# High and low parts of the probabilities summed in PSUM: three 256-column products per chunk in place of one of 512 and one of 256

## The chip, the cores and the metric

One Trainium2 chip; the kernel runs as one launch on all 8 of its cores, four on each of two dies. The metric is the device time of the slowest core in microseconds (us), as the median of several runs. Each core works alone: it has the context of one of the two batch rows and 32 of that row's 128 tokens.

## The reference

A decoder layer with cross-attention, a state-space block and a mixture of experts follow one another; the change touches the cross-attention alone. Cut to that:

```python
q = (layernorm(x) @ Wq)              # 16 heads of 128
k, v = ctx @ Wk, ctx @ Wv            # 8 key/value heads of 128, each used by 2 query heads
attn = softmax(q @ k.T / sqrt(128))  # over 2048 context rows, masked
x = x + (attn @ v) @ Wo
x = x + ssm_block(layernorm(x))
x = x + moe(layernorm(x))
```

## The kernel before

The weights of keys and values are moved to the other side of each product, so that a core multiplies with the context itself: scores are `(q Wk^T) ctx^T`, and the attention's sum is `probs @ ctx`, which is then multiplied by Wv and Wo. The 16 query heads are 16 units (`NU`), two units with one key/value head are a stage `s` (8 stages, the last is `LAST` = 7). The context has 16 chunks (`ST`) of 128 rows.

To keep float32 accuracy with TensorE's one-instruction float32r products, each operand is split into a high part (rounded to float32r) and a low part (the rest), and three of the four products are summed. For the attention's sum, `pt[s % 2][:, t]` holds, for chunk `t`, 512 columns: the high parts of unit 0 and unit 1 (128 tokens each), then the low parts of unit 0 and unit 1. The context's high part is `ctx_hi[:, t]`, its low part `ctx_lo[:, t]`; both are 128x128 stationary operands.

- `context_high(s, t, heads)` (L463) multiplies `ctx_hi[:, t]` with all 512 columns. The result lies in a PSUM bank of 512 columns: columns 0 to 255 collect the high parts of the probabilities, columns 256 to 511 the low parts. The argument `heads` picks one unit or both.
- `context_low(s, t)` (L469) multiplies `ctx_lo[:, t]` with the 256 columns of high parts and adds them into columns 0 to 255. At the last chunk it signals `pv`.
- `take_outT(s)` on VectorE (L1021) waits for `pv`, adds the two halves of the bank with a reduction over 512 columns into `outT` (256 columns) and signals `pv_read`. ScalarE and GpSimd then split `outT` again (`high_outT`, `low_outT`), and TensorE projects it (`project_v`, `project_out`: L399 to L401).

Stages 0 to 6 run these products as `sums`, 16 chunks of one high and one low product each, placed by hand between the scores (`bank_scores`, L436 to L440) and the transposes of the probabilities (`turn_probs`, L450) of the stage that follows. Stage 7 has nothing behind it that could run beside it. There TensorE first runs `context_high` over unit 0 alone for all 16 chunks, and then `last_sums`, which has `context_high` over unit 1 alone and `context_low` for both. In stage 7, one call with one unit covers 2 x 128 = 256 columns. The sum lies in a bank of `sc_ps`, and VectorE reads it in two halves, one unit each (L1114), for the two products `last_out` (L500). Between the end of the sums and `last_out` TensorE runs 6 transposes of the identity (`keep_clock`, L506, `WARM_OUT`).

Each engine works through its instructions in the written order; semaphores hold one engine for another. Each matmul has a weight load of its own in the instruction stream (1163 matmuls, 1163 loads).

Of the kernel before, what the change touches and what calls it, by code (L numbers as in the profile page):

```python
# [5 lines left out]
ALU = mybir.AluOpType  # L6
ACT = mybir.ActivationFunctionType
AX_X = mybir.AxisListType.X
# [8 lines left out]
P = 128  # L17
# [45 lines left out]
def cross_attention_ssm_moe(nc, x, live_row, ctx, ctx_t, mask, wqk, wvo, wv_t, win_t, small_by_row, small_by_head, wout_t, w1, w2, out):  # L63
    with ExitStack() as stack:
        def sem(name):
            return stack.enter_context(nc.semaphore(name))
# [41 lines left out]
        pt = [a_sb("pt0", [P, ST, BANK], F32R)]  # L108
# [8 lines left out]
        ctx_hi = a_sb("ctx_hi", [P, ST, P], F32R)  # L117
# [11 lines left out]
        outT = a_sb("outT", [P, 2 * P])  # L129
# [98 lines left out]
        pv, pv_read, outThi_ok, outT_ok = sem("pv"), sem("pv_read"), sem("outThi_ok"), sem("outT_ok")  # L228
# [20 lines left out]
        LAST = NKV - 1  # L249

        def pv_bank(s):
            return sc_ps[:, 0] if s == LAST else pv_ps[:]
# [144 lines left out]
        def _(pe):  # L397
# [55 lines left out]
            def context_high(s, t, heads):  # L453

                if t % (ST // 2) == 0 and s == 0:
                    pe.wait_ge(ctx_low, t // (ST // 2) + 1)
                if t == 0 and 0 < s < LAST:
                    pe.wait_ge(pv_read, s)
                if t == 0 and s == LAST:
                    pe.wait_ge(masked, 4 * (NU - 1) + 1)  # L460
                if t % 4 == 0:
                    pe.wait_ge(turned_lo, 4 * (2 * s + heads.stop - 1) + t // 4 + 1)
                nc.tensor.matmul(pv_bank(s).rearrange("p (z h t) -> p z h t", z=2, h=2)[:, :, heads], ctx_hi[:, t],  # L463
                                 pt[s % 2][:, t].rearrange("p (z h t) -> p z h t", z=2, h=2)[:, :, heads],
                                 start=(t == 0 and heads.start == 0), stop=False)

            def context_low(s, t):

# [39 lines left out]
            def sums(p, ts):  # L508
                if p >= 0:
                    for t in ts:  # L510
                        context_high(p, t, slice(0, 2))
                        context_low(p, t)

            def last_sums(ts):
                for t in ts:
                    context_high(LAST, t, slice(1, 2))
                    context_low(LAST, t)
# [106 lines left out]
            for t in range(ST):  # L624
                context_high(LAST, t, slice(0, 1))
                if t == ST // 2 - 1:
                    turn_probs(NU - 1, 0)
# [20 lines left out]
            for k in range(KT):  # L648
                last = nc.tensor.matmul(tr_ps[:, 1, k * TAIL:(k + 1) * TAIL], xn2[:, k * P:(k + 1) * P], picks,
                                        start=True, stop=True)  # L650
# [10 lines left out]
            def in_project(bank, at, j, src):  # L661
                cols = src.shape[2]
                for k in range(KT):
# [18 lines left out]
                             start=True, stop=False)  # L682
            nc.tensor.matmul(pv_ps[:, NH * OWN:2 * NH * OWN], ones[:], steps_ht, start=False, stop=True).then_inc(seg_ps, 1)

            for j in range(NJ):
                for k in range(KT):
                    last = nc.tensor.matmul(sc_ps[:, 3, j * OWN:(j + 1) * OWN], win[:, k, j * P:(j + 1) * P], x2T_own[:, k, CW:],
                                            start=(k == 0), stop=(k == KT - 1))
# [30 lines left out]
            for j in range(NJ):  # L719
                if j == NJ // 2:  # L720
                    pe.wait_ge(sq_ok, 1)
                    for i in range(NJ):
# [3 lines left out]
                                        start=(j == 0), stop=(j == NJ - 1))  # L726
# [16 lines left out]
            for k in range(KT):  # L743
                last = nc.tensor.matmul(pv_ps[:, 0:E], x3T[:, k].rearrange("p g t -> p (g t)"), gate[:, k],
                                        start=(k == 0), stop=(k == KT - 1))
# [234 lines left out]
        def _(dve):  # L980
# [35 lines left out]
            def take_outT(s):  # L1016

                dve.wait_ge(pv, s + 1)
                if s >= 1:
                    dve.wait_ge(outT_ok, s)  # L1020
                nc.vector.tensor_reduce(outT[:], pv_bank(s).rearrange("p (z t) -> p t z", z=2), AX_X, ALU.add).then_inc(pv_read, 1)  # L1021

            def low_v(s):
                low_copy(v_lo[:], misc_ps[:, 0:2 * P], v_hi[:], vhi_ok, s + 1, v_ok)
# [19 lines left out]
            for n in range(NU):  # L1044
                i, u = divmod(n, 2)
                if u == 0 and i >= 3:
                    take_outT(i - 2)
# [3 lines left out]
                if n == 3:  # L1051
                    low_probs(2, 0)
                    mask_bank(3, 3)
                    unit_max(3)
                    low_probs(2, 1)
                    low_qk(2)
                    take_outT(0)
                    low_probs(2, 2)
                    low_probs(2, 3)
                    continue  # L1060
# [35 lines left out]
            dve.wait_ge(negmax, NU)  # L1096
            nc.vector.tensor_scalar(any_valid[:], nmax[:, (NU - 1) % 2:(NU - 1) % 2 + 1], -MASKED / 2, None, ALU.is_lt).then_inc(any_ok, 1)
            take_outT(LAST - 1)
            low_probs(NU - 1, 0)
            low_probs(NU - 1, 1)  # L1100
# [10 lines left out]
            dve.wait_ge(pv, LAST + 1)  # L1111
            dve.wait_ge(outT_ok, LAST)
            for h in range(2):
                nc.vector.tensor_reduce(outT[:, h * P:(h + 1) * P], pv_bank(LAST).rearrange("p (z h t) -> p h t z", z=2, h=2)[:, h],  # L1114
                                        AX_X, ALU.add).then_inc(pv_read, 1)

            dve.wait_ge(y_ok, 2 * LAST + 1)
            nc.vector.scalar_tensor_tensor(out=base[:], in0=yacc[:], scalar=any_valid[:], in1=x_sb[:],
# [189 lines left out]
```

## Time and profile before

| | us |
|---|---|
| median of 3 runs | 183.92 (183.81 to 184.54) |
| the profiled execution's own time | 184.4 |
| its span, first to last instruction, slowest core (4) | 182.7 |
| spans of the eight cores | 180.6 to 182.7 |
| TensorE matmuls busy in the span | 170.3 (93%) |
| VectorE, ScalarE, GpSimd busy | 117.5, 101.9, 56.2 |

The profile is taken on the slowest core. A matmul's listed duration overlaps the next one's, so the cost of one in a stream is read from the distance of starts or from the chain that ended last, in which each piece counts only the time until the next takes over. Lines such as L463 are lines of the kernel before; a shape such as 128x512 is partitions by columns.

### The profile page before, as it was taken

To read this page: it belongs to the slowest core of one execution; us is meant where nothing else is said; L and a number is where in the kernel's file an instruction comes from. 1 tells how busy PE (TensorE), PEld (TensorE's weight loads), DVE (VectorE), ACT (ScalarE), POOL (GpSimd) and SP (SyncE) were. 2 spreads that over 40 slices of the span, in tenths; PEclk is the share of its full clock that TensorE was granted. 3 is DMA by queue.
4 is the path that set the end of the run, shared out by engine and by line. 5 is a ranking of instruction groups with operands and counts; after the bars stand their busy time and mean duration, and the time that the engine had idled before them with its cause. 6 is when DMAs were issued, how large, how long until landed. Compare 5 with 4: busy or idle time off the path is not lost.

```text
span 182.7 us, 3140 instructions; the slowest of 8 cores (180.6 to 182.7 us)
## 1 busy us (share of the span) xinstructions
PE 170.3 (93%) x1163; PEld 145.7 (80%) x1163; DVE 117.5 (64%) x383; ACT 101.9 (56%) x179; POOL 56.2 (31%) x71
## 2 busy tenths in 40 slices
PE   5739999999999999999999999999999999998972
PEld 4628888888888988898898888888889898985540
DVE  0347897669496758757794868497775545853541
ACT  2451768374658656584747485657648530764540
POOL 2348996024003600640091028004601331042000
PEclk9987999999999999999999999999999999999999
DMA  5995799602300040023005000200013880000000
GB/s 147 257 287 183 257 428 302 240 5 64 84 0 2 9 138 0 0 69 80 0 0 135 12 0 2 72 0 4 12 59 88 307 291 11 4 0 0 4 0 7
DMA packets 5347, 16.25 MB, mean 89 GB/s; under 512 B 724, under 2 KB 1748, under 8 KB 4948
## 3 DMA queue, kind: packets, MB, share of 16 engines
q1 hardware_dynamic: 5188, 15.72, 27.7%
q10 hardware_dynamic: 144, 0.33, 0.5%
q8 instruction: 9, 0.15, 0.3%
q14 instruction: 6, 0.05, 0.1%
HBM read 16.02 MB, written 0.03 MB: 88 GB/s over the span
## 4 chain that ended last, share of the span: by engine, by line
PE 85%; DMA 5%; DVE 4%; issue 2%; POOL 1%; ACT 1%; SPq 0%; POOLq 0%; DVEq 0%
PE tr_ps L450 15%; PE pv_ps L463 14%; PE sc_ps L436 8%; PE sc_ps L440 8%; PE sc_ps L437 8%; PE pv_ps L469 7%; DMA ctxT_raw<-in_ctx_t 5%; PE misc_ps L418 3%; PE sc_ps L463 2%; PE misc_ps L425 2%; PE sc_ps L664 2%; PE sc_ps L769 2%; PE misc_ps L400 1%; PE misc_ps L401 1%; PE misc_ps L399 1%
## 5 line engine op out<-in xcount | busy, mean ns | idle before, releaser
L783 ACT CAST pt<-tr_ps 128x512 fp32r<-128x512 f32 x64 | 36.7, 588 | 45.4 <-PE tr_ps L450 45.4
L1013 DVE TENSOR_TENSOR pt<-tr_ps,pt 128x512 fp32r<-128x512 f32 x64 | 43.4, 688 | 16.7 <-ACT pt L783 16.7
L1002 DVE CUSTOM_DVE_ANT_0 probs<-sc_ps,pen 128x512 f32<-128x512 f32 x64 | 43.3, 686 | 16.8 <-issue 16.7
L463 PE MATMUL pv_ps<-pt,ctx_hi 128*128 128x512 f32 x112 | 43.9, 418 | 0.0
L450 PE MATMUL tr_ps<-ident,probs 128*128 128x128 f32 x256 | 37.4, 273 | 0.1
L450 PEld LDWEIGHTS tr_ps<-ident,probs 128*128 128x128 f32 x256 | 30.6, 140 | 6.1 <-issue 1.0
L788 ACT ACTIVATE probs<-probs,nmax 128x2048 f32<-128x2048 f32 x16 | 32.2, 2010 | 4.7 <-DVE nmax L1007 4.1
L436 PE MATMUL sc_ps<-ctxT_hi,qk_hi 128*128 128x512 f32 x64 | 29.0, 454 | 3.4 <-ACT qk_hi L823 3.4
L469 PE MATMUL pv_ps<-pt,ctx_lo 128*128 128x256 f32 x112 | 31.3, 280 | 0.0
L329 POOL TENSOR_TENSOR outT_lo<-outT,outT_hi 128x256 fp32r<-128x256 f32 x7 | 5.1, 729 | 81.4 <-ACT outT_hi L796 81.4
L440 PE MATMUL sc_ps<-ctxT_hi,qk_lo 128*128 128x512 f32 x64 | 25.9, 404 | 0.0
L437 PE MATMUL sc_ps<-ctxT_lo,qk_hi 128*128 128x512 f32 x64 | 25.8, 403 | 0.0
L463 PEld LDWEIGHTS pv_ps<-pt,ctx_hi 128*128 128x128 f32 x112 | 21.1, 188 | 3.9 <-issue 0.3
L469 PEld LDWEIGHTS pv_ps<-pt,ctx_lo 128*128 128x128 f32 x112 | 21.2, 189 | 0.5
L436 PEld LDWEIGHTS sc_ps<-ctxT_hi,qk_hi 128*128 128x128 f32 x64 | 12.5, 196 | 5.1 <-ACT qk_hi L823 3.7
L440 PEld LDWEIGHTS sc_ps<-ctxT_hi,qk_lo 128*128 128x128 f32 x64 | 12.4, 194 | 3.0 <-DVE qk_lo L993 0.2
L437 PEld LDWEIGHTS sc_ps<-ctxT_lo,qk_hi 128*128 128x128 f32 x64 | 12.5, 195 | 1.1
L336 POOL TENSOR_TENSOR yacc<-yacc,y_new 128x256 f32<-128x256 f32 x14 | 10.4, 740 | 6.0 <-ACT y_new L812 5.4
L325 POOL TENSOR_TENSOR wvo_lo<-wvo_sb,wvo_hi 128x640 fp32r<-128x640 f32 x7 | 11.0, 1568 | 0.6
L323 POOL TENSOR_TENSOR wvo_hi<-wvo_sb,zero 128x640 fp32r<-128x640 f32 x7 | 8.8, 1252 | 0.0
L418 PE MATMUL misc_ps<-xnT,wqk_sb 128*128 128x128 f32 x64 | 8.6, 277 | 0.0
L506 PE MATMUL tr_ps<-ident 128*128 128x128 f32 x44 | 6.8, 308 | 1.9 <-POOL ident L308 1.9
(211 smaller groups left out, 227.5 us busy)
## 6 DMA issues: line engine op xcount, KB each, us to landing
w_sb<-in_w SPq DMA_DIRECT2D x1, 3072.0 KB, 12.8
w_sb<-in_w SPq DMA_DIRECT2D x1, 2992.0 KB, 20.1
wvo_sb<-in_wvo SPq DMA_DIRECT2D x8, 320.0 KB, 3.2
wqk_sb<-in_wqk SPq DMA_DIRECT2D x7, 320.0 KB, 5.1
win<-in_win_t SPq DMA_DIRECT2D x1, 1288.0 KB, 12.0
ctxT_raw<-in_ctx_t SPq DMA_DIRECT2D x2, 512.0 KB, 7.7
wout<-in_wout_t SPq DMA_DIRECT2D x1, 512.0 KB, 9.3
wqk_sb<-in_wqk ACTq DMA_DIRECT2D x1, 320.0 KB, 3.5
```

The source lines that it names most:

```text
L325: pool.tensor_tensor(wvo_lo[:, i % 2], wvo_sb[:], wvo_hi[:, i % 2].bitcast(F32), ALU.subtract).then_inc(wvo_split, 1)
L418: last = nc.tensor.matmul(misc_ps[:, h * P:(h + 1) * P], wqk_sb[:, p % 2, k * 2 * P + h * P:k * 2 * P + (h + 1) * P], xnT[:, k], start=(k ...
L436: nc.tensor.matmul(sc_ps[:, j], qk_hi[:, buf, cols], ctxT_hi[:, js], start=True, stop=False)
L437: nc.tensor.matmul(sc_ps[:, j], qk_hi[:, buf, cols], ctxT_lo[:, js], start=False, stop=False)
L440: nc.tensor.matmul(sc_ps[:, j], qk_lo[:, buf, cols], ctxT_hi[:, js], start=False, stop=True).then_inc(scores, 1)
L450: last = nc.tensor.transpose(tr_ps[:, g % 2, s * P:(s + 1) * P], probs[:, m % 2, t * P:(t + 1) * P], ident[:])
L463: nc.tensor.matmul(pv_bank(s).rearrange("p (z h t) -> p z h t", z=2, h=2)[:, :, heads], ctx_hi[:, t], pt[s % 2][:, t].rearrange("p (z h t) ...
L469: last = nc.tensor.matmul(pv_bank(s)[:, 0:2 * P], ctx_lo[:, t], pt[s % 2][:, t, 0:2 * P], start=False, stop=(t == ST - 1))
L783: nc.scalar.copy(pt[(m // 2) % 2][:, 4 * g:4 * g + 4, c:c + P], tr_ps[:, g % 2].rearrange("p (s t) -> p s t", s=4)).then_inc(turned_hi, 1)
L788: nc.scalar.activation(probs[:, n % 2], probs[:, n % 2], ACT.Exp, bias=nmax[:, n % 2:n % 2 + 1], scale=1.0, accum_out=zsum[:, n:n + 1]).th ...
L1002: nc.vector.tensor_tensor_reduce(probs[:, n % 2, js], sc_ps[:, j], pen[:, js], SCALE, -3e38, ALU.add, ALU.max, mx[:, n % 2, j:j + 1]).then ...
L1013: nc.vector.tensor_tensor(buf[:, t4, 2 * P + c:3 * P + c], tr_ps[:, g % 2].rearrange("p (s t) -> p s t", s=4), buf[:, t4, c:c + P].bitcast ...
```

## The change

`context_high` no longer sends the high and low parts of the probabilities to different columns in one product. It runs two products with the same stationary operand, one for the high parts (`z` = 0) and one for the low parts (`z` = 1), and both add into the same columns: 256 where both units are taken, 128 where one is. `context_low` stays. VectorE's reductions over the two halves become copies of columns 0 to 255, in stages 0 to 6 one copy of 256 columns, in stage 7 two copies of 128.

```diff
-                nc.tensor.matmul(pv_bank(s).rearrange("p (z h t) -> p z h t", z=2, h=2)[:, :, heads], ctx_hi[:, t],
-                                 pt[s % 2][:, t].rearrange("p (z h t) -> p z h t", z=2, h=2)[:, :, heads],
-                                 start=(t == 0 and heads.start == 0), stop=False)
+                for z in range(2):
+                    nc.tensor.matmul(pv_bank(s)[:, heads.start * P:heads.stop * P], ctx_hi[:, t],
+                                     pt[s % 2][:, t, (2 * z + heads.start) * P:(2 * z + heads.stop) * P],
+                                     start=(t == 0 and z == 0 and heads.start == 0), stop=False)
...
-                nc.vector.tensor_reduce(outT[:], pv_bank(s).rearrange("p (z t) -> p t z", z=2), AX_X, ALU.add).then_inc(pv_read, 1)
+                nc.vector.tensor_copy(outT[:], pv_bank(s)[:, 0:2 * P]).then_inc(pv_read, 1)
...
-                nc.vector.tensor_reduce(outT[:, h * P:(h + 1) * P], pv_bank(LAST).rearrange("p (z h t) -> p h t z", z=2, h=2)[:, h],
-                                        AX_X, ALU.add).then_inc(pv_read, 1)
+                nc.vector.tensor_copy(outT[:, h * P:(h + 1) * P], pv_bank(LAST)[:, h * P:(h + 1) * P]).then_inc(pv_read, 1)
```

## Rows read from the trace of the kernel before

**Rows 1.** The page: busy time of TensorE, and its busy tenths in 40 slices.
```profile
PE 170.3 (93%) x1163; PEld 145.7 (80%) x1163; DVE 117.5 (64%) x383; ACT 101.9 (56%) x179; POOL 56.2 (31%) x71
...
PE   5739999999999999999999999999999999998972
```

**Rows 2.** Busy time by stretch: start:end, length, then each engine; granted clock, DMA share.
```profile
core 4: us, PE busy (x) PEld busy (x) DVE busy (x) ACT busy (x) POOL busy (x), PEclk, DMA share, GB/s
...
74.50:91.54 17.04, 17.04 (x109) 15.05 (x108) 12.15 (x40) 10.73 (x18) 4.95 (x5) 1.00 0.15 40
...
139.80:149.50 9.70, 9.70 (x80) 9.17 (x79) 3.77 (x9) 5.72 (x14) 3.09 (x5) 1.00 0.96 303
```

**Rows 3.** Waits of TensorE's matmuls: us in total, times, longest; the two longest.
```profile
PE sc_ps L436 <- ACT qk_hi L823: 3.4, 1, 3.4
PE tr_ps L506 <- POOL ident L308: 1.9, 1, 1.9
```

**Rows 4.** Chain that ended last, 137 to 151 us: start, us on the chain, what.
```profile
137.63 0.23 PE pv_ps L463
...
139.36 0.12 PE misc_ps L399
...
140.07 0.96 PE sc_ps L463 x8
141.03 0.44 PE tr_ps L450 x4
...
147.58 0.12 PE sc_ps L463
...
149.50 0.66 PE tr_ps L506 x6
150.16 0.57 PE sc_ps L500 x2
```

**Rows 5.** Timeline of TensorE in stage 1: start, duration, instruction.
```profile
42.43 0.47 PE L463 MATMUL pv_ps<-pt,ctx_hi 128*128 128x512 f32 x1
...
45.01 0.28 PE L469 MATMUL pv_ps<-pt,ctx_lo 128*128 128x256 f32 x1
...
46.43 0.28 PE L469 MATMUL pv_ps<-pt,ctx_lo 128*128 128x256 f32 x1
```

**Rows 6.** Groups of TensorE by form: count, busy us, mean ns, idle before.
```profile
L463 PE MATMUL pv_ps<-pt,ctx_hi 128*128 128x512 f32 x112 | 43.9, 418 | 0.0
...
L463 PE MATMUL sc_ps<-pt,ctx_hi 128*128 128x256 f32 x32 | 6.3, 288 | 0.0
...
L658 PE MATMUL misc_ps<-win,x2T 128*128 128x8 f32 x4 | 0.5, 235 | 0.0
```

**Rows 7.** The chain again, over the whole span: products of few columns, and L418's.
```profile
46.70 0.89 PE misc_ps L418 x8
...
155.22 0.34 PE misc_ps L658 x4
...
159.86 1.71 PE sc_ps L687 x16
```

**Rows 8.** Groups of VectorE by form: reductions and copies from PSUM.
```profile
L1021 DVE TENSOR_REDUCE outT<-pv_ps 128x256 f32<-128x512 f32 x7 | 4.8, 692 | 4.0 <-PE pv_ps L469 4.0
...
L1114 DVE TENSOR_REDUCE outT<-sc_ps 128x128 f32<-128x256 f32 x2 | 0.8, 419 | 0.8 <-PE sc_ps L469 0.8
...
L1240 DVE COPY hT<-misc_ps 128x256 f32<-128x256 f32 x1 | 0.4, 425 | 0.8 <-PE misc_ps L760 0.8
...
L1244 DVE COPY res<-sc_ps 128x64 f32<-128x64 f32 x1 | 0.2, 225 | 0.4 <-PE sc_ps L736 0.4
```

**Rows 9.** Timeline of VectorE: the first reduction of stages 0 to 6.
```profile
38.55 0.69 DVE L1021 TENSOR_REDUCE outT<-pv_ps 128x256 f32<-128x512 f32 x1 [1.42 <-PE pv_ps L469]
```

**Rows 10.** Timeline of all engines where stage 7's sums end.
```profile
149.34 0.82 PE L506 MATMUL tr_ps<-ident 128*128 128x128 f32 x6
149.54 0.76 DVE L1114 TENSOR_REDUCE outT<-sc_ps 128x128 f32<-128x256 f32 x2 [0.84 <-PE sc_ps L469]
150.02 0.73 PEld L500 LDWEIGHTS sc_ps<-wvo_last,outT 128*128 128x128 f32 x4
150.02 1.13 PE L500 MATMUL sc_ps<-wvo_last,outT 128*128 128x256 f32 x4
...
150.82 0.48 DVE L1124 SCALAR_TENSOR_TENSOR base<-sc_ps,rz_any,base 128x256 f32<-128x256 f32 x1
151.41 0.48 DVE L1124 SCALAR_TENSOR_TENSOR x<-sc_ps,rz_any,base 128x256 f32<-128x256 f32 x1
```

## The prediction, made before the changed kernel ran

> **What bounds the kernel now.** I read the busy times first: TensorE 170.3 us of 182.7, and a 9 in nearly every slice from the fourth on [rows 1]. A busy matmul may still be a waiting one, so I took the stretches next. A middle stage lasts 17.04 us and TensorE is busy for all of it; stage 7's sums, 139.80 to 149.50, are 9.70 us of 9.70, at a granted clock of 1.00 [rows 2]. VectorE is busy for 12.15 and 3.77 us of the two. Then the waits: the only long ones of TensorE lie before the first scores [rows 3]; between 15 and 149 us no matmul waits for another engine. So in the attention every nanosecond added to TensorE's stream is added to the end, and work taken from VectorE is worth nothing unless TensorE waits for it somewhere. Last I read the chain from 137 to 151 us, for what a product costs in a stream: not its listed duration (288 ns for 256 columns [rows 6]) but the distance to the next.
>
> **Stages 0 to 6: 112 chunks.** Before, a chunk is one product of 512 columns and one of 256. Five chunks take the chain from 137.63 to 139.36, 0.346 us each [rows 4]; in stage 1, low product to low product four chunks apart, 45.01 to 46.43, it is 0.355 [rows 5]. I take 0.351. After, a chunk is three products of 256 columns, the first two with the same weights. Six such products of `project_out` (three per sum into the same columns, as the new ones) run from 139.36 to 140.07, 0.118 us each; eight high products of stage 7 take 0.96 us, 0.12 each [rows 4]. Three are 0.355 to 0.36; I take 0.357. The difference is 6 ns a chunk, between 0 (0.355 against 0.355) and 14 (0.36 against 0.346). Over 112 chunks [rows 6]: **+0.7 us, between 0 and +1.6**. The streamed columns are 768 either way; what is added is one more product's fixed part. A second load of the same weights isn't dropped: the warm-up transposes all use the identity, each has its own load in the stream, and six of them take 0.66 us [rows 4].
>
> **Stage 7: 32 calls with one unit.** Here is most of the cost. Before, each is one product of 256 columns at 0.12 us [rows 4, 6]. After, it is two products of 128 columns. No float32r product of 128 columns is in the trace. The nearest rows, all with a load of 128 weight columns:
> - transposes with 128 columns, four in 0.44 us: 0.11 each [rows 4];
> - products of 32 columns, sixteen in 1.71 us: 0.107 each [rows 7]. A quarter of the columns costs nearly the same, so something that doesn't shrink with the columns sets the pace, and the weight load is what these have in common;
> - products of 8 columns, four in 0.34 us: 0.085 each [rows 6, 7]; a group so short says less, as its ends count in;
> - a float32r product of 256 columns: 0.12, as the upper end, since half of it shouldn't cost more unless the second rival holds.
>
> I take 0.11, by the row with as many columns. A call then costs 0.22 in place of 0.12: 32 x 0.10 = **+3.2 us**, between 32 x (0.17 - 0.12) = +1.6 and 32 x 0.12 = +3.8. Nothing covers it: the stretch is full on TensorE, and the two engines that feed it (ScalarE and VectorE, 5.72 and 3.77 us of 9.70 [rows 2]) would only become earlier.
>
> The Trainium skill gives another price: in TensorE: Matmul & The Clock Gate, section Back-to-back issue gap, a stream of weight load and matmul pairs runs at about 81 ns for 128 columns and 131 ns for 512. By its 81 ns, an estimate, stage 7 would pay 32 x (0.162 - 0.12) = 1.3 us. The trace disagrees with it at 512 columns (about 0.23 [rows 4]) and, by the 32-column row, at few columns too.
>
> **VectorE in stages 0 to 6.** The reduction of 512 columns takes 692 ns, a copy of 256 columns from PSUM 425 [rows 8], so 7 x 0.267 = 1.9 us of VectorE go. On TensorE's path: **0**. What waits for `pv_read` is stage s + 1's first high product; the reduction at 38.55 ends at 39.24, that product starts at 42.43, 3.2 us later, behind scores that TensorE has to do anyway [rows 5, 9]. The cover is gone only if VectorE is over 3 us late.
>
> **The end of stage 7.** The two reductions of 419 ns become copies of 128 columns: between copies of 64 (225 ns) and 256 columns (425 ns) that is about 292 [rows 8], 0.127 less. This is on the path, but another thing ends there at once: the first reduction ends at 149.54 + 0.42 = 149.96 and the load of `last_out` starts at 150.02, where the six warm-up transposes (from 149.34, 0.11 apart) also leave the engine, at about 150.00 [rows 10]. What is late next is thus the warm-up. Gain between 0 and 0.13; I take 0.05. The second copy gives nothing, since VectorE's own sums (150.82 and 151.41, 0.48 each) follow one another [rows 10]. All that comes after starts as much later as the sums end later.
>
> **Sum.** +0.7 + 3.2 - 0.05 = +3.8 us. On the profiled execution, 184.4 us (span 182.7 and 1.7 around it), that is 188.2. That execution lies 0.5 above the median of the runs, so on 183.92 it is **187.7 us**, 2.1% slower.
>
> **The rivals.**
> - *The load is partly hidden.* With 0.085 us for 128 columns [rows 7], stage 7 pays 1.6 us: +0.7 + 1.6 - 0.05 = +2.2, **186.1 us**. Against it: the sixteen products at 0.107. The Trainium skill's 81 ns, named above, comes out close to this one.
> - *The short float32r product loses its speed.* A plain float32 product is two instructions; L418's with 128 columns take 0.89 us for eight, 0.111 each, so 0.22 us a product [rows 7]. If a float32r product of 128 columns cost as much as that, stage 7 would pay 32 x (0.44 - 0.12) = +10.3 us: **194.9 us**. For it: every float32r product in the trace has 256 or 512 columns, so nothing shows that it can't. Against it: the pace at 256 and 512 columns is one product's, 0.12 and 0.23, without a step.
> - *Not slower: only the columns count.* From 256 to 512 columns a product grows from 0.119 to 0.232 us, 0.44 ns a column. If two loads of equal weights in a row cost nothing beyond that, a 128-column product costs 0.119 - 128 x 0.44 ns = 0.063, stage 7 pays 32 x 0.006 = +0.2, the chunks' difference is at its lower end of 0, and the whole is **184.1 us**, within 0.5% of before. It decides below about 0.07 us for a 128-column product (there 32 x 0.02 = 0.6 us, with the chunks' 0.3). Against it: the transposes on one identity, 0.11 each [rows 4], and the 32-column products [rows 7], both far above.
>
> **How the numbers follow.** The forecast has a chance of 0.70: two near rows agree on 0.107 to 0.11 and the stretch has no idle time. The partly hidden load has 0.10, the lost speed 0.11, only the columns 0.07; 0.02 is left for a gain that I don't see, as TensorE waits for nothing that the change shortens. The range takes in the forecast and the first rival, together 0.80: from 1.6 with no cost in the chunks and the whole gain at the end, 183.92 + 1.6 - 0.13 = 185.4, to both upper ends, 183.92 + 3.8 + 1.6 = 189.3. About 0.5% is what a measurement of this kernel can tell from no change. Slower by more: 0.70 + 0.10 + 0.11 = 0.91; within it 0.07; faster 0.02.
>
> **What the changed profile would show.** Chain pieces of 0.11 us for the 128-column products, 64 of them; stage 7's sums, 9.70 us before, at about 12.9; a middle stage 17.04 before, at about 17.1 (0.23 at most on top); TensorE still without waits there; VectorE's copies near 0.425 and 0.29 us, with the end of stage 7 no shorter. I am wrong if the 128-column pieces are near 0.06 or near 0.22, or if TensorE waited somewhere in the attention for a reduction.

## The result, and the profile after

The changed kernel takes 187.96 us (median of 4 runs, 187.53 to 188.72) against 184.15 for the kernel before, run beside it (4 runs, 183.81 to 184.54): a ratio of 1.019, 95% interval 1.0152 to 1.0228, 3.8 us slower. The profiled execution took 187.64 us, with spans of 184.3 to 185.9 us on the eight cores (180.6 to 182.7 before).

First the page: TensorE's busy time and count, the groups of products that the change made, and VectorE's copies (count, busy us, mean ns).

```profile
PE 174.7 (94%) x1307; PEld 155.8 (84%) x1307; DVE 115.5 (62%) x383; ACT 101.8 (55%) x179; POOL 56.3 (30%) x71
...
L464 PE MATMUL pv_ps<-pt,ctx_hi 128*128 128x256 f32 x224 | 44.6, 293 | 0.0
...
L464 PE MATMUL sc_ps<-pt,ctx_hi 128*128 128x128 f32 x64 | 9.3, 263 | 0.0
...
L1022 DVE COPY outT<-pv_ps 128x256 f32<-128x256 f32 x7 | 3.0, 424 | 4.2 <-PE pv_ps L470 4.2
...
L1115 DVE COPY outT<-sc_ps 128x128 f32<-128x128 f32 x2 | 0.5, 286 | 1.6 <-PE sc_ps L470 1.6
```

There are 144 more matmuls, 112 in stages 0 to 6 and 32 in stage 7, and as many more weight loads [rows 1]. VectorE has 2.0 us less to do. The waits of TensorE's matmuls in the changed kernel (total us, times, longest) begin as in [rows 3]:

```profile
PE sc_ps L436 <- ACT qk_hi L824: 1.9, 1, 1.9
PE tr_ps L507 <- POOL ident L308: 1.9, 1, 1.9
```

No line of this view lies in the attention after the first scores, before or after. The view counts the waits of matmuls alone; a weight load that waits isn't in it, and there is one, below. Now busy time by stretch in the changed kernel, columns as in [rows 2], for stage 7's sums:

```profile
core 6: us, PE busy (x) PEld busy (x) DVE busy (x) ACT busy (x) POOL busy (x), PEclk, DMA share, GB/s
...
140.27:152.96 12.69, 12.69 (x109) 12.16 (x109) 3.48 (x8) 5.37 (x14) 3.68 (x5) 1.00 0.70 250
```

TensorE is again busy for the whole stretch, at a granted clock of 1.00. (The 9.70 us of [rows 2] begin 0.27 us ahead of the chain's first piece of these sums, this stretch begins with it.) Where the time came from is read from the chain that ended last (start, us on the chain, what). Before, on core 4, two pieces that [rows 4] doesn't have, the first scores and VectorE's first sum behind stage 7:

```profile
12.06 0.50 PE sc_ps L436
...
150.82 0.49 DVE base L1124
```

After, on core 6:

```profile
11.71 0.50 PE sc_ps L436
...
140.27 1.74 PE sc_ps L464 x16
...
150.24 0.17 PE sc_ps L464 x2
150.41 0.17 PE sc_ps L470
...
152.96 0.66 PE tr_ps L507 x6
...
154.15 0.49 DVE base L1124
```

| stretch on the chain | before | after | difference |
|---|---|---|---|
| first scores to stage 7's first product | 12.06 to 140.07: 128.01 | 11.71 to 140.27: 128.56 | +0.55 |
| stage 7's sums | 140.07 to 149.50: 9.43 | 140.27 to 152.96: 12.69 | +3.26 |
| end of the sums to VectorE's first sum | 149.50 to 150.82: 1.32 | 152.96 to 154.15: 1.19 | -0.13 |
| from there to the end of the span | 31.88 | 31.75 | -0.13 |

The first stretch depends on the core, as the chain enters the scores at different places: behind ScalarE's `qk_hi` (at about 12 us on the two cores of the table), behind GpSimd's `ctxT_lo` (at about 14) or behind a product of L425 (at about 18). On the two cores of the table TensorE's granted clock was 0.57 in the first 4 us of the stretch, before and after. Within each of the other classes the kernels differ by as much: 120.70 to 120.80 becomes 121.23 to 121.26, 124.21 to 124.47 becomes 124.91 to 124.97. The second and third stretch are the same on all eight cores within 0.02 us. The last row isn't a difference of the kernels: over the cores it is 31.73 to 31.91 before and 31.74 to 31.82 after. The spans differ by 3.2 only, since the first scores of the second execution began 0.35 us earlier and its last stretch was 0.13 shorter. So the change costs 0.55 + 3.26 - 0.13 = +3.7 us, and nearly all of it is paid in stage 7, where sixteen products of 128 columns take 1.74 us, 0.109 each. (The 0.17 of two such products ahead of a `context_low` is no price of its own: with the 0.17 of `context_low` the three take 0.34, which is 2 x 0.11 and the 0.12 of a 256-column product.)

The +0.55 is the difference of a cost and a gain. The cost shows in a middle stage on the chain after:

```profile
74.22 0.87 PE tr_ps L450 x8
...
91.40 0.87 PE tr_ps L450 x8
```

It takes 17.18 us where the kernel before took 17.04 [rows 2], 0.14 more or about 9 ns a chunk. The gain lies behind VectorE's first sum, at 38.55 before [rows 9]. VectorE and TensorE's weight loads (PEld; in brackets the idle time before them), first before on core 4, then after on core 6:

```profile
39.16 1.28 DVE L1013 TENSOR_TENSOR pt<-tr_ps,pt 128x512 fp32r<-128x512 f32 x2
39.96 0.95 PEld L450 LDWEIGHTS tr_ps<-ident,probs 128*128 128x128 f32 x8 [0.48 <-issue]
```

```profile
38.29 0.42 DVE L1022 COPY outT<-pv_ps 128x256 f32<-128x256 f32 x1 [1.45 <-PE pv_ps L470]
38.63 1.28 DVE L1014 TENSOR_TENSOR pt<-tr_ps,pt 128x512 fp32r<-128x512 f32 x2
39.43 0.95 PEld L450 LDWEIGHTS tr_ps<-ident,probs 128*128 128x128 f32 x8 [0.22 <-issue]
```

The profile names no releaser for these transposes of stage 1, but the kernel does: they wait for `turned_lo`, which VectorE's L1013 (L1014) signals, and VectorE has those instructions right behind `take_outT(0)`. In both kernels the load starts 0.80 us after VectorE's pair does. The pair starts 0.61 us after the reduction and 0.34 after the copy, and the idle time of the load falls by 0.26, on all eight cores alike (0.48 to 0.50 before, 0.22 after). So by an estimate from these rows the products of stages 0 to 6 cost 0.55 + 0.26 = 0.8 us, some 7 ns a chunk, and VectorE's shorter copy gives 0.26 us back, in this one place.

### The profile page after: what moved, and what is told of

It is laid out like the page before. It is cut to its first block, busy times and chain, and to the rows that moved or that the text cites. A ratio compares the mean times of both kernels' runs of the same rounds, so it can differ in the third digit from the quotient of the medians.

```text
span 185.9 us, 3428 instructions; the slowest of 8 cores (184.3 to 185.9 us)
## 1 busy us (share of the span) xinstructions
PE 174.7 (94%) x1307; PEld 155.8 (84%) x1307; DVE 115.5 (62%) x383; ACT 101.8 (55%) x179; POOL 56.3 (30%) x71
## 4 chain that ended last, share of the span: by engine, by line
PE 86%; DMA 5%; DVE 4%; issue 2%; POOL 1%; ACT 1%; SPq 0%; POOLq 0%; DVEq 0%
PE tr_ps L450 15%; PE pv_ps L464 14%; PE sc_ps L436 8%; PE sc_ps L440 8%; PE sc_ps L437 8%; PE pv_ps L470 7%; DMA ctxT_raw<-in_ctx_t 5%; PE misc_ps L418 3%; PE sc_ps L464 3%; PE misc_ps L425 2%; PE sc_ps L665 1%; PE sc_ps L770 1%; PE sc_ps L470 1%; PE misc_ps L399 1%; PE misc_ps L401 1%
## 5 line engine op out<-in xcount | busy, mean ns | idle before, releaser
L1014 DVE TENSOR_TENSOR pt<-tr_ps,pt 128x512 fp32r<-128x512 f32 x64 | 43.3, 688 | 19.7 <-ACT pt L784 19.6
L464 PE MATMUL pv_ps<-pt,ctx_hi 128*128 128x256 f32 x224 | 44.6, 293 | 0.0
L464 PEld LDWEIGHTS pv_ps<-pt,ctx_hi 128*128 128x128 f32 x224 | 35.4, 190 | 1.5 <-issue 0.3
L464 PE MATMUL sc_ps<-pt,ctx_hi 128*128 128x128 f32 x64 | 9.3, 263 | 0.0
L418 PE MATMUL misc_ps<-xnT,wqk_sb 128*128 128x128 f32 x64 | 8.9, 284 | 0.0
```

The source lines that it names most:

```text
L418: last = nc.tensor.matmul(misc_ps[:, h * P:(h + 1) * P], wqk_sb[:, p % 2, k * 2 * P + h * P:k * 2 * P + (h + 1) * P], xnT[:, k], start=(k ...
L464: nc.tensor.matmul(pv_bank(s)[:, heads.start * P:heads.stop * P], ctx_hi[:, t], pt[s % 2][:, t, (2 * z + heads.start) * P:(2 * z + heads.s ...
L1014: nc.vector.tensor_tensor(buf[:, t4, 2 * P + c:3 * P + c], tr_ps[:, g % 2].rearrange("p (s t) -> p s t", s=4), buf[:, t4, c:c + P].bitcast ...
```

## The experiments

The trace leaves questions that it can't answer alone. Do the parts add up? Why does a product of 128 columns cost nearly as much as one of 256: because its weight load sets the pace, or because float32r products of under 256 columns run at half rate? Both give 0.109 us. Is a second load of equal weights cheaper? And what was late at the end of stage 7? The diffs are shortened; `...` and the words in parentheses stand for what is left out.

**The change in stages 0 to 6 alone.**

```diff
+                if s < LAST:
+                    for z in range(2):
+                        nc.tensor.matmul(pv_bank(s)[:, heads.start * P:heads.stop * P], ctx_hi[:, t], ...)
+                else:
                     nc.tensor.matmul(pv_bank(s).rearrange("p (z h t) -> p z h t", z=2, h=2)[:, :, heads], ctx_hi[:, t], ...)
```

(`take_outT` copies, the two reductions of stage 7 stay.)

> The change in stages 0 to 6 alone; stage 7 as in the kernel before. Prediction's term: +0.7 us (0 to +1.6). From the changed kernel's trace, where the stretch from the first scores to stage 7's first product is about 0.55 longer on each core: +0.55 us, ratio about 1.003; stage 7's sums stay at 9.43 us on the chain and the way from their end to the first VectorE sum at 1.32. Rival: VectorE's 1.9 us less in these stages do help somewhere, then the time is the same or shorter.

Measured: 185.12 us (13 runs) against 184.85 (17 runs), ratio 1.0003, interval 0.9973 to 1.0034. That is too wide to tell 0.55 us from nothing. The chain does; here on core 4, whose class was 124.21 to 124.47 before:

```profile
14.68 0.50 PE sc_ps L436
...
139.63 0.96 PE sc_ps L469 x8
...
149.05 0.66 PE tr_ps L512 x6
...
150.37 0.49 DVE base L1130
```

From 14.68 to 139.63 it is 124.95, as in the changed kernel; on six of the cores the stretch lies in the changed kernel's classes within 0.01. Core 5 with 123.40, where the chain enters at another product, and core 6 with 129.87, where the granted clock was 0.50 in the first 4 us and 0.73 in the next, lie in none of either kernel. Stage 7's sums are 9.42 and the end 1.32, as before. So this part costs 0.55 us net. The load of stage 1's transposes stands idle for 0.21 to 0.22 us on all eight cores, as in the changed kernel: the expectation's rival is right that VectorE's shorter copy helps somewhere, but the products cost more than it gives. A run with VectorE's copies alone was not made.

**The change in stage 7 alone.**

```diff
+                if s == LAST:
+                    for z in range(2):
+                        nc.tensor.matmul(pv_bank(s)[:, heads.start * P:heads.stop * P], ctx_hi[:, t], ...)
+                else:
                     nc.tensor.matmul(pv_bank(s).rearrange("p (z h t) -> p z h t", z=2, h=2)[:, :, heads], ctx_hi[:, t], ...)
```

(The two reductions of stage 7 become copies, `take_outT` keeps its own.)

> The change in stage 7 alone, with the copies at its end; stages 0 to 6 as before. If the parts add up: stage 7's sums 12.69 us on the chain in place of 9.43, the way from their end to the first VectorE sum 1.18 in place of 1.32, together +3.1 us, ratio about 1.017. Rival: the parts hide in one another, then this one gives the whole +3.8 or under +2.5.

Measured: 187.96 us (6 runs) against 184.85, ratio 1.0155, interval 1.0105 to 1.0205, so 2.9 us. The chain on core 0:

```profile
14.72 0.50 PE sc_ps L436
...
139.13 1.74 PE sc_ps L465 x16
...
151.81 0.66 PE tr_ps L512 x6
...
153.00 0.49 DVE base L1129
```

From 14.72 to 139.13 it is 124.41, the class of before; the sums take 12.68 and the end 1.19, as in the changed kernel. With the reductions kept in stages 0 to 6, the load of stage 1's transposes stands idle for 0.48 to 0.49 us, as before. The parts add up and nothing of one hides in the other.

**What sets the pace of a 128-column product: fewer weight columns.** In stage 7 the product with the low parts loads half of the stationary operand:

```diff
                 for z in range(2):
+                    rows = HD if s == LAST and z == 1 else P
-                    nc.tensor.matmul(pv_bank(s)[:, heads.start * P:heads.stop * P], ctx_hi[:, t],
+                    nc.tensor.matmul(pv_bank(s)[0:rows, heads.start * P:heads.stop * P], ctx_hi[:, t, 0:rows],
```

> The changed kernel, but in stage 7 the product with the low parts (z = 1) loads only 64 of the 128 weight columns and so leaves out half of the rows of its result; its 128 moving columns stay. If the weight load sets the pace of a 128-column product: the second product of each call falls from 0.109 us towards 0.055, and stage 7's sums from 12.69 to about 11.0 us. If float32r products of under 256 columns stream their columns at half rate (128 columns in 0.109 us): nothing changes, 12.7 us.

Measured: one run, 187.22 us. The chain on the slowest core, and its loads by form (mean ns behind the busy time):

```profile
141.54 1.32 PE sc_ps L465 x16
...
152.57 0.66 PE tr_ps L508 x6
```

```profile
L465 PEld LDWEIGHTS sc_ps<-pt,ctx_hi 128*128 128x128 f32 x32 | 5.9, 190 | 0.0
L465 PEld LDWEIGHTS sc_ps<-pt,ctx_hi 128*64 128x64 f32 x32 | 4.4, 137 | 0.0
```

Sixteen products, half of them with 64 weight columns, take 1.32 us in place of 1.74: each of those eight costs (1.74 - 1.32) / 8 = 0.053 less, about half of 0.109, with the same 128 moving columns. Stage 7's sums are 11.03, where the load theory said 11.0 and half-rate columns 12.7. The weight load sets the pace. (A half load also leaves half of the result's rows without the low parts, so half as much is written; the next run writes half as much per product too, and keeps the pace.)

**The same question from the other side: fewer moving columns.** Each 128-column product of stage 7 becomes two of 64, with the full load:

```diff
                 for z in range(2):
+                    for q in range(parts):                      # 2 in stage 7, else 1
+                        at = heads.start * P + q * width        # width is 64 in stage 7
-                    nc.tensor.matmul(pv_bank(s)[:, heads.start * P:heads.stop * P], ctx_hi[:, t], ...)
+                        nc.tensor.matmul(pv_bank(s)[:, at:at + width], ctx_hi[:, t], ...)
```

> The changed kernel, but in stage 7 each 128-column product is two of 64 columns, with the same 128 weight columns loaded for each. If the weight load sets the pace: a call costs 4 x 0.107 to 0.109 us in place of 2, stage 7's sums are 32 x 0.218 = 7.0 us longer, about 19.7. If the columns do, at half rate under 256: 64 columns cost 0.055 and the stretch stays near 12.7.

Measured: one run, 198.71 us, and stage 7's sums at 23.1 us on two cores and 24.7 on the other six. That is more than either theory gave. The chain on the slowest core, and its stretches (columns as in [rows 2]):

```profile
139.26 3.57 PE sc_ps L468 x32
...
143.76 6.67 PE sc_ps L468 x32
...
154.36 0.36 PE sc_ps L468 x4
154.72 0.20 PE sc_ps L474
```

```profile
139.26:142.80 3.54, 3.54 (x34) 3.54 (x33) 0.00 (x0) 1.32 (x5) 2.18 (x3) 0.96 1.05 312
142.80:143.70 0.90, 0.90 (x7) 0.90 (x6) 0.00 (x0) 0.00 (x0) 0.00 (x0) 0.50 1.05 355
...
149.00:151.00 2.00, 2.00 (x10) 2.00 (x11) 0.00 (x0) 0.00 (x0) 0.00 (x0) 0.50 0.00 0
...
152.00:153.00 1.00, 1.00 (x3) 0.39 (x3) 0.26 (x1) 0.86 (x2) 0.00 (x0) 0.61 0.00 0
153.00:155.00 2.00, 2.00 (x18) 1.81 (x17) 1.26 (x3) 1.07 (x2) 0.00 (x0) 1.00 0.00 0
```

Two things lie in it. In the first eight chunks of unit 0, at a granted clock of 0.96 on the mean, 32 products of 64 columns take 3.57 us, 0.112 each, as much as one of 128 columns. Half-rate columns would have given 0.055. Four of them and a `context_low` take 0.36 + 0.20 = 0.56 later on, at a clock of 1.00, where two of 128 columns and a `context_low` take 0.34: 0.22 more, two further loads. So the load theory holds at this end too. The rest is a granted clock of 0.50 (1.2 GHz) from about the end of these eight chunks to between 152 and 153 us: the second eight take 6.67 us, 0.208 a product.

**Equal weights in a row.** Stage 7's pass over unit 0 runs eight chunks with the high parts, then the same eight with the low parts, so that no two neighbours share their weights:

```diff
-            for t in range(ST):
-                context_high(LAST, t, slice(0, 1))
...
+            for half in range(2):
+                for z in range(2):
+                    for t in range(half * ST // 2, (half + 1) * ST // 2):
+                        high_product(LAST, t, slice(0, 1), z)
...
```

> The changed kernel, but in stage 7's pass over unit 0 the products run as eight chunks with the high parts and then the same eight with the low parts, so that no two products in a row have the same weights. If every product pays for its own load, equal weights or not: sixteen products still take 1.74 us on the chain. If the second of two equal loads was cheaper: they take longer.

Measured: one run, 188.37 us. The chain on the slowest core:

```profile
141.00 1.74 PE sc_ps L468 x16
...
143.20 1.74 PE sc_ps L468 x16
```

The same 1.74, and 12.68 to 12.70 for the sums on all cores. The second of two equal loads is not cheaper.

**The end of stage 7: half of the warm-up,** on the changed kernel and on the kernel before. The edit is `WARM_OUT` from 6 to 3 in both.

> The changed kernel with 3 warm-up transposes in place of 6 between stage 7's sums and the last product. If the warm-up is what is late there once VectorE copies: the way from the end of the sums to the first VectorE sum falls from 1.18 us by up to 0.1. If VectorE's copy still sets it: it stays at 1.18.

> The kernel before with 3 warm-up transposes in place of 6. The prediction held that the warm-up and the reduction end at about the same time (150.00 and 149.96 us), so that a faster copy alone would gain 0.05. If the reduction alone is what is late: the way from the end of the sums to the first VectorE sum stays at 1.32 us. If the warm-up bound it: up to 0.1 shorter.

Measured: one run each, 188.97 and 185.98 us, with the longest first stretch (128.55 to 128.78 us) on six of the first one's cores; the question is decided in the timelines, here those of the slowest cores, columns as in [rows 10]. The changed kernel with 6 transposes:

```profile
152.80 0.82 PE L507 MATMUL tr_ps<-ident 128*128 128x128 f32 x6
153.00 0.49 DVE L1115 COPY outT<-sc_ps 128x128 f32<-128x128 f32 x2 [1.64 <-PE sc_ps L470]
153.35 0.73 PEld L501 LDWEIGHTS sc_ps<-wvo_last,outT 128*128 128x128 f32 x4
```

The changed kernel with 3:

```profile
154.04 0.49 PE L507 MATMUL tr_ps<-ident 128*128 128x128 f32 x3
154.24 0.49 DVE L1115 COPY outT<-sc_ps 128x128 f32<-128x128 f32 x2 [1.63 <-PE sc_ps L470]
154.58 0.73 PEld L501 LDWEIGHTS sc_ps<-wvo_last,outT 128*128 128x128 f32 x4 [0.29 <-DVE outT L1115]
...
155.38 0.48 DVE L1124 SCALAR_TENSOR_TENSOR base<-sc_ps,rz_any,base 128x256 f32<-128x256 f32 x1 [0.26 <-PE sc_ps L501]
```

The kernel before with 3:

```profile
150.97 0.76 DVE L1114 TENSOR_REDUCE outT<-sc_ps 128x128 f32<-128x256 f32 x2 [0.84 <-PE sc_ps L469]
151.45 0.73 PEld L500 LDWEIGHTS sc_ps<-wvo_last,outT 128*128 128x128 f32 x4 [0.42 <-DVE outT L1114]
...
152.25 0.48 DVE L1124 SCALAR_TENSOR_TENSOR base<-sc_ps,rz_any,base 128x256 f32<-128x256 f32 x1
```

From the start of VectorE's reduction to its first sum the kernel before takes 1.28 us with 6 transposes (149.54 to 150.82 [rows 10]) and 1.28 with 3 (150.97 to 152.25); the changed kernel 1.15 with 6 (153.00 to 154.15) and 1.14 with 3 (154.24 to 155.38). The warm-up sets nothing in either. In all four the load of the last product starts 0.34 to 0.48 us after VectorE does, when its first instruction is done. With 3, TensorE merely stands idle until then: its load waits 0.29 and 0.42 us for VectorE.

## Why the prediction was right, and where it wasn't

- **The bound.** TensorE's stream set the time in the attention: the stretches were full before and after, and the costs came through to the end, 3.7 us on the chain and 3.8 in the medians. That TensorE waits for nothing there was wrong in one place (VectorE, below).
- **Stage 7: +3.2 forecast, +3.26 measured.** The 128-column product was taken at 0.11, by the transposes of as many columns; it is 0.109. The reading of the 32-column row, that what doesn't shrink with the columns is the weight load, was an argument; the half loads (0.053 less each) and the 64-column products (0.112 each) show it.
- **Stages 0 to 6: +0.7 forecast, +0.55 measured, and close by luck.** The products cost some 7 ns a chunk, 9 in a middle stage, where 6 were taken: about 0.8 us, inside the bounds of 0 and 1.6. A gain of 0.26 that was put at nothing took the sum below the forecast. The runs in time couldn't tell the 0.55 from nothing; the chain could, within each class of cores.
- **VectorE in stages 0 to 6: 0 forecast, 0.26 us gained, a step that failed.** Its copies take 0.424 us where 0.425 was read from another copy. But the prediction asked only what waits for `pv_read`, and found 3 us of cover. It didn't ask what stands behind the reduction in VectorE's own order: there the instructions that TensorE's transposes of stage 1 need, whose load stood idle for 0.48 us. That TensorE waited in the attention behind a reduction is one of the prediction's own signs of being wrong. It was missed as the waits were read from the matmuls, and this idle time lies before a weight load.
- **The end of stage 7: the other step that failed.** The prediction held that reduction and warm-up end at about the same time, that "what is late next is thus the warm-up", and took 0.05 of 0.127. The copies take 0.286 us each (0.292 was interpolated) and the whole 0.13 came off the path. The warm-up was never late: with 3 transposes nothing is shorter. That its last transpose leaves the engine 0.02 us before the load starts was a coincidence, read as a tie. The load needs `outT` as its stationary operand, so it started when VectorE's first instruction was done, and only then.
- **The rivals.** A partly hidden load (0.085) fell at 0.109; the group of four products that it rested on was too short to read a pace from. Lost speed (0.22) and only the columns (0.063) fell with the same number. The 81 ns that the Trainium skill names in TensorE: Matmul & The Clock Gate, Back-to-back issue gap, was not reached by these products either: 109 ns with 128 columns of four bytes to load. The section LDWEIGHTS (loading the stationary operand) of TensorE: Matmul & The Clock Gate in the Trainium skill puts a load at columns / 1.2, in ns; by it, an estimate, 128 columns are 107 ns and 64 are 53. At a granted clock of 1.00 the trace agrees, with 0.109 us and, for half the columns, 0.053 less; at 0.50 the products of 64 columns with the full load took 0.208.

## What to carry to other kernels

A product has two prices, that of its moving columns and that of its weight load, and pays the larger, as far as the shapes of these runs show: with 128 four-byte weight columns the load is about 0.109 us here, so cutting a 256-column product (0.12) into two of 128 nearly doubles it, while cutting one of 512 into two of 256 costs some 7 to 9 ns. Before work is moved from another engine to the one that bounds the stretch, price it in the bounding engine's stream, shape by shape; the shapes at the end of a kernel can differ from those of its middle, as here. To know what the move gives back, ask what stands behind the work in the other engine's order, and count the idle time before TensorE's weight loads among the waits. And where two engines seem to end together, ask which of them the next instruction needs: shorten the other, and see whether anything moves.

## What the runs showed that was not expected

With products of 64 columns TensorE's granted clock fell to 0.50 although the engine was busy in every stretch: 139.26 to 142.80 us was 3.54 of 3.54 busy, and 142.80 to 151.00 ran at 0.50 and was full as well. It was 0.61 in the stretch from 152 to 153 us, where `fold_wvo`'s products of 512 columns ran, and 1.00 from 153 us. On the slowest core the second eight chunks took 6.67 us where the first took 3.57, and with the slower pieces behind them this is where the time beyond the load theory went. The changed kernel, with products of 128 columns in the same place, kept a clock of 1.00 in all of these sums. What in the short products the clock responds to was not tried.
